# Softmax maxima by halves of the queries, and no drain between halves and batches, in a four-layer graph attention kernel

**Profiler page.** How to read it: one execution, slowest core, us unless ns; L and a number is a source line. 1 busy time by engine, 2 the same in 40 slices (tenths; PEclk the granted TensorE clock), 3 DMA queues, 4 the chain that set the end, 5 groups by cost and what they waited for, 6 DMA issues and landing times. The chain is left out here.

```text
span 5844.3 us, 78415 instructions
## 1 busy us (share of the span) xinstructions
PE 5207.4 (89%) x25344; PEld 2663.5 (46%) x25344; DVE 3805.6 (65%) x5502; ACT 2481.2 (42%) x2944; POOL 2620.7 (45%) x1363
## 2 busy tenths in 40 slices
PE   6999999999999988999999999788789999999997
PEld 3454544545354443444444444377634444444443
DVE  5756565756656526677766767377677767776774
ACT  2535444353535432444444444455424444344434
POOL 1425343342524333555665656300025555556556
PEclk7999999999999997999999999899879999899988
DMA  4223132222223103323232332233223232313230
GB/s 122 72 74 84 49 89 68 66 81 61 82 74 85 40 29 84 80 63 98 68 99 62 88 89 69 83 109 119 83 80 92 55 92 66 97 55 91 66 91 28
DMA packets 333026, 450.51 MB, mean 77 GB/s; under 512 B 62322, under 2 KB 226546, under 8 KB 332618
## 3 DMA queue, kind: packets, MB, share of 16 engines
q1 hardware_dynamic: 332618, 445.17, 27.3%
HBM read 222.89 MB, written 68.52 MB: 50 GB/s over the span
## 5 line engine op out<-in xcount | busy, mean ns | idle before, releaser
L1344 POOL TENSOR_TENSOR L_probs<-L_probs,L_edge_t 128x1024 f32<-128x1024 f32 x768 | 1876.0, 2443 | 2131.7 <-ACT L_probs L919 2124.8
L1096 DVE TENSOR_REDUCE L_max_part<-L_small 128x1 f32<-128x512 f32 x2880 | 1879.9, 685 | 979.0 <-PE L_small L623 946.3
L623 PE MATMUL L_small<-L_k_stack,L_q_stack 96*128 96x512 f32 (+1 forms) x2880 | 1393.6, 524 | 131.9 <-DVE L_max_part L1096 87.0
L919 ACT ACTIVATE L_probs<-L_big 128x1024 f32<-128x1024 f32 x768 | 786.3, 1024 | 1462.6 <-PE L_big L654 1461.9
L1141 DVE TENSOR_TENSOR L_probs<-L_big,L_edge_t 128x1024 f32<-128x1024 f32 x768 | 937.5, 1221 | 397.2 <-ACT L_big L919 390.5
L654 PE MATMUL L_big<-L_q_stack,L_k_stack 98*128 98x512 f32 (+1 forms) x3072 | 995.1, 437 | 122.4 <-DVE L_probs L1141 64.4
L623 PEld LDWEIGHTS L_small<-L_k_stack,L_q_stack 96*128 96x128 f32 (+1 forms) x2880 | 541.2, 197 | 943.7 <-DVE L_max_part L1096 504.7
L670 PE MATMUL L_pv<-L_probs,L_v 128*32 128x512 f32 x6144 | 900.5, 661 | 0.3
L676 PE MATMUL L_rowsum<-L_probs,ones 128*32 128x512 f32 x6144 | 858.7, 633 | 0.0
L919 ACT ACTIVATE L_big<-L_big 128x1024 f32<-128x1024 f32 x768 | 782.4, 1019 | 32.2 <-PE L_big L654 31.4
L654 PEld LDWEIGHTS L_big<-L_q_stack,L_k_stack 98*128 98x128 f32 (+1 forms) x3072 | 586.1, 203 | 431.5 <-DVE L_probs L1141 156.9
(11 more groups left out here) (128 smaller groups left out, 4534.4 us busy)
## 6 DMA issues: line engine op xcount, KB each, us to landing
L_edge_t<-adj_turned SPq DMA_DIRECT2D x256, 256.0 KB, 5.2
L_q_stack<-L_split_hi SPq DMA_DIRECT2D x384, 128.0 KB, 2.3
L_k_stack<-L_split_hi SPq DMA_DIRECT2D x384, 128.0 KB, 2.4
L_adj<-in_adj SPq DMA_DIRECT2D x128, 256.0 KB, 3.0
adj_turned<-L_edge_t SPq DMA_DIRECT2D x128, 256.0 KB, 2.1
L_adj<-in_adj SPq DMA_DIRECT2D x64, 512.0 KB, 3.6
L_q_stack<-L_split_lo SPq DMA_DIRECT2D x192, 128.0 KB, 2.4
L_k_stack<-L_split_lo SPq DMA_DIRECT2D x192, 128.0 KB, 2.4
```

The lines of the kernel that those rows point to most:

```text
L623: pe.matmul(tile[:, :], qs[g][0:k_max, h, c * P:(c + 1) * P], ks[g][0:k_max, h, mh * HALF:(mh + 1) * HALF], start=True, stop=True).then_in ...
L919: act.activation(out, tile[:, :], ACT.Exp).then_inc(exp_done, 1)
L1096: dve.tensor_reduce(max_part[:, h * NC + c, mh:mh + 1], tile[:, :], AX.X, ALU.max).then_inc(max_taken, 1)
L1344: pool.tensor_tensor(pr, pr, et[:, mc, None, nh * HALF:(nh + 1) * HALF].to_broadcast([P, 2, HALF]), ALU.mult).then_inc(probs_ready[0], 1)
```

**Starting point.**

| what | value |
|---|---|
| median of three runs | 5845.45 us (5836.92 to 5849.52) |
| the profiled execution | 5846.11 us, span 5844.3 us |
| TensorE matmul busy | 5207.4 us (89%) |
| VectorE busy | 3805.6 us (65%) |
| ScalarE busy | 2481.2 us (42%) |
| GpSimd busy | 2620.7 us (45%) |
| mean granted TensorE clock | 0.913 |

**Reference program.**

```python
scores = jnp.einsum('bihd,bjhd->bhij', Q, K) / jnp.sqrt(jnp.float32(hd))
scores = scores + (soul_bias + jnp.log(adjacency + EPS))[:, None, :, :]
attn = jax.nn.softmax(scores, axis=-1)
out = jnp.einsum('bhij,bjhd->bihd', attn, V).reshape(B, N, D)
return out + x
```

**Modification.** In L1 and L3 the maxima of the two halves of the queries have tables, rows and semaphores of their own. The last 24 units of a phase's own second half are scored in its own steps 0 to 5, and its rows are sent in step 6; the other 40 units belong to the next phase, whose first half is sent in step 13. L0 keeps all 64 units in the phase ahead, but the rows are sent in two halves. The last two steps' `attend` and `sum_probs` of a phase run in steps 0 and 1 of the next one (in L0 only between the two phases of a batch). In L1 and L3 `project_v` moves into steps 7 and 9 of the second phase, with two buffers of values; the closing addition of the residual moves from ScalarE (copy) and GpSimd (add) to one VectorE operation. The units of a step are dealt anew, with 16 or 12 of them in step 12 between the matmuls of the projection. The prologues load and project queries and keys first, do only 40 of 64 units in L1 and L3, and the transfers of the DMA queue are put into another order. The loops over batches are written out.

```diff
 
 X_TURNS = {6: ((0, 0), (0, 1)), 11: ((1, 0), (1, 1))}
 QK_STEP = 12
-MAX_STEPS = (4,) * QK_STEP + (8, 4, 4, 0)
-assert sum(MAX_STEPS) == MAX_UNITS
-CLOSE_STEPS = (7, 9)
-WEIGHT_LOADS = {"L0": (8, 8), "L1": (9, 0), "L3": (3, 3)}
-
-
-def prologue_jobs(turns_adj):
+V_STEPS = (7, 9)
+CLOSE_STEPS = (8, 10)
+MAX_STEPS = {"L0": ((0,) + (4,) * 7 + (3,) * 4 + (16, 4, 2, 2),) * 2,
+             "L1": ((4,) * 6 + (2, 4, 2, 4, 2, 2, 16, 2, 2, 4), (4,) * 7 + (2, 4, 2, 4, 4, 12, 2, 2, 4))}
+MAX_STEPS["L3"] = MAX_STEPS["L1"]
+assert all(sum(steps) == MAX_UNITS for pair in MAX_STEPS.values() for steps in pair)
+ROWS_STEP_L0 = STEPS - 1
+OWN_UNITS = 24
+OWN_ROWS_STEP, NEXT_ROWS_STEP = 6, 13
+for _steps in MAX_STEPS["L1"]:
+    assert sum(_steps[:OWN_ROWS_STEP]) >= OWN_UNITS
+    assert sum(_steps[:NEXT_ROWS_STEP]) >= OWN_UNITS + MAX_UNITS // 2
+WEIGHT_LOADS = {"L0": (6, 2, 8), "L1": (4, 5, 0), "L3": (2, 1, 3)}
+
+
+def prologue_jobs(is_l0):
 
     jobs = []
-    for v in range(MAX_UNITS // 2):
-        if turns_adj and v in (12, 14, 17, 19, 22, 24, 27, 29):
+    for v in range(MAX_UNITS // 2 if is_l0 else (MAX_UNITS - OWN_UNITS) // 2):
+        if v == 10:
+            jobs.append(("qk", 1))
+        if v == MAX_UNITS // 4 and not is_l0:
+            jobs.append(("rows", 0))
+        if is_l0 and v in (12, 14, 17, 19, 22, 24, 27, 29):
             jobs.append(("et", sum(what == "et" for what, _ in jobs)))
...
+def unit_of(u):
+
+    nh, h, c, mh = u // MAX_UNITS_HALF, u % MAX_UNITS_HALF // (2 * HC), u // 2 % HC, u % 2
+    return nh, h, nh * HC + c, mh
...
 
         def jobs_at(g, s, first, last):
+            nb, ng = (0, 1) if g == 0 else (1, 0)
+            final = g == 1 and last
             maxima, others = [], []
-            if g == 0:
-                if is_l0 and s < 8:
-                    others.append(("et", 0, 1, s))
-                nb, ng = 0, 1
-            else:
-                if last:
-                    return maxima, others
-                nb, ng = 1, 0
-            here = not (is_l0 and g == 0) or first
-            if here:
-                u0 = sum(MAX_STEPS[:s])
-                maxima = [("max", nb, ng, u) for u in range(u0, u0 + MAX_STEPS[s])]
-            if is_l0 and g == 1 and s >= 8:
-                others.append(("et", 1, 0, s - 8))
+            units = range(sum(max_steps[g][:s]), sum(max_steps[g][:s + 1]))
+            if not is_l0:
+                for u in units:
+                    if u < OWN_UNITS:
+                        maxima.append(("max", 0, g, u + MAX_UNITS - OWN_UNITS))
+                    elif not final:
+                        maxima.append(("max", nb, ng, u - OWN_UNITS))
+                if s == OWN_ROWS_STEP:
+                    maxima.append(("max_rows", 0, g, 1))
+                if s == NEXT_ROWS_STEP and not final:
+                    maxima.append(("max_rows", nb, ng, 0))
+            elif not final and (g == 1 or first):
+                maxima = [("max", nb, ng, u) for u in units]
+                if s == ROWS_STEP_L0:
+                    maxima.append(("max_rows", nb, ng, 0))
+            if is_l0 and g == 0 and s < NC:
+                others.append(("et", 0, 1, s))
+            if is_l0 and g == 1 and s >= NC and not last:
+                others.append(("et", 1, 0, s - NC))
...
                 others += [("ca", 1, 0), ("ca", 1, 1)]
-            if s == STEPS - 1 and here:
...
 
-            n = 6 if len(maxima) > 4 else 3
+            n = len(maxima) if len(maxima) > 8 else 6 if len(maxima) > 4 else 3
...
-                pe.wait_ge(max_loaded[g], (b + 1) * (2 * DMA))
                 for s in range(STEPS):
                     maxima, others = jobs_at(g, s, first, last)
+                    if s % NC == 0:
+                        pe.wait_ge(max_loaded[g][s // NC], (b + 1) * (2 * DMA))
                     score(b, g, s, 0)
                     score(b, g, s, 1)
...
                     if s >= LAG:
                         attend(b, g, s - LAG)
                         sum_probs(b, g, s - LAG)
+                    elif g == 1:
+                        attend(b, 0, STEPS - LAG + s)
+                        sum_probs(b, 0, STEPS - LAG + s)
+                    elif not (first or is_l0):
+                        attend(b - 1, 1, STEPS - LAG + s)
+                        sum_probs(b - 1, 1, STEPS - LAG + s)
                     second = second_jobs(maxima, others)
...
                     if s == QK_STEP and not last:
+                        between = [(b, j) for j in maxima[2:]]
+                        half = len(between) // 2
+                        project_qk(b + 1, g, 0, between[:half])
+                        project_qk(b + 1, g, 1, between[half:])
+                    if g == 1 and s in V_STEPS and not (last or is_l0):
                         between = [(b, j) for j in maxima[2:6]]
-                        project_qk(b + 1, g, 0, between[0:2])
-                        project_qk(b + 1, g, 1, between[2:4])
-                        second = second[len(between):]
+                        project_v(b + 1, V_STEPS.index(s), between)
                     if g == 0 and not (first or is_l0) and s in CLOSE_STEPS:
-                        close_half(b - 1, CLOSE_STEPS.index(s), False)
-                    for j in second:
+                        between = [(b, j) for j in maxima[2:6]]
+                        close_half(b - 1, CLOSE_STEPS.index(s), False, between)
+                    for j in second[len(between):]:
                         do_job(b, j)
-                attend(b, g, STEPS - 2)
-                sum_probs(b, g, STEPS - 2)
-                if g == 1 and not (last or is_l0):
-                    project_v(b + 1, 0)
-                attend(b, g, STEPS - 1)
-                sum_probs(b, g, STEPS - 1)
-                if g == 1 and not (last or is_l0):
-                    project_v(b + 1, 1)
-
-            def close_half(b, j, last):
+                if g == 1 and (is_l0 or last):
+                    for s in range(STEPS - LAG, STEPS):
+                        attend(b, 1, s)
+                        sum_probs(b, 1, s)
...
-            graph(0, True, False)
-            n_small_loop, n_big_loop = n_small, n_big
-            with pe.Fori(1, last_b) as b:
-                ring_readers(b)
-                graph(b, False, False)
-            assert (n_small - n_small_loop) % 2 == 0 and (n_big - n_big_loop) % 2 == 0
-            ring_readers(last_b)
-            graph(last_b, False, True)
+            for b in range(BATCH):
+                graph(b, b == 0, b == last_b)
 
 
...
+                    if g == 1 and s in V_STEPS and not (last or is_l0):
+                        copy_v(b + 1, V_STEPS.index(s))
                     if g == 0 and not (first or is_l0):
                         if s in CLOSE_STEPS:
-                            close_half(b - 1, CLOSE_STEPS.index(s))
+                            big_slot()
                         if is_l3 and s - 3 in CLOSE_STEPS:
                             y_norm(b - 1, CLOSE_STEPS.index(s - 3))
+                    if s == LAG - 1 and g == 1:
+                        copy_pv(b, 1)
+                    if s == LAG - 1 and g == 0 and not (first or is_l0):
+                        copy_pv(b - 1, 3)
                     if s == NC + LAG - 1:
                         copy_pv(b, 2 * g)
                     maxima, others = jobs_at(g, s, first, last)
...
+
+            def add_close(b, j):
+
+                if is_l1:
+                    dve.wait_ge(res_loaded[0], (b + 1) * DMA)
+                else:
+                    dve.wait_ge(c_biased, b * 2 + j + 1)
+                dve.wait_ge(c_made, b * C_TILES + j + 1)
+                dve.tensor_tensor(y[j], y[j], big_slot()[:, :].rearrange("p (c d) -> p c d", d=D), ALU.add
+                                  ).then_inc(out_ready if is_l1 else y_ready, 1)
 
```

More of the change, by code:

```diff
@@ L29 @@
 MAX_UNITS = GH * NC * 2
+MAX_UNITS_HALF = MAX_UNITS // 2
+ROWS = GH * HC
 LAG = 2
@@ L110, in attention_layer @@
         recip_bc = sb("recip_bc", [P, HALF])
[L111 to L114, removed]
+        row_sets = 1 if is_l0 else 2
+        rows = 2 * ROWS // row_sets
+        max_part = [sb(f"max_part{i}", [P, rows, 2]) for i in range(row_sets)]
+        neg_max = [sb(f"neg_max{i}", [P, rows]) for i in range(row_sets)]
+        max_hi = [sb(f"max_hi{i}", [rows, P], F32R) for i in range(row_sets)]
+        max_lo = [sb(f"max_lo{i}", [rows, P], F32R) for i in range(row_sets)]
         wq, wk, wv = (sb(f"w{c}", [P, KC, D]) for c in "qkv")
@@ L119, in attention_layer @@
             res = sb("residual", [P, NC, D])
+            y = [res[:, j * HC:(j + 1) * HC, :] for j in range(2)]
         if is_l1:
@@ L319, in stack @@
                     hi, lo = split_hi[which], split_lo[which]
                     for i, part in enumerate((hi, hi, lo) if which == 0 else (hi, lo, hi)):
[L321 to L328, removed]
```

(201 more changed lines are left out.)

322 lines of the change are left out of this document (140 added, 182 removed).

**Predicted.** The prediction took TensorE to bound L1 and L3. Savings of 250 us (borders of L1 and L3), 40 (L0) and 50 (prologues) made 5845 - 340, about 5,500 us, with 5,400 to 5,640 us in 8 cases of 10.

**After the run.** Run time went down by 6.5%.

The changed kernel takes 5,459.85 us (median of four runs, 5,457.47 to 5,468.4) against 5,841.18 us for the kernel before (5,835.37 to 5,849.52): a ratio of 0.9348, 95% interval 0.9335 to 0.9362, 381 us less. The profiled execution spans 5,459.7 us with a mean granted clock of 0.962 (0.913 before).

The account below looks back on a forecast made before the run.

Parts of the forecast that it names:

- the chain of maxima and rows: At phase borders, TensorE waits for turned maxima and rows' DMA, then the clock falls; about 10.5 us lost around one L1 border.
- attend as the filler of the border: At phase borders, attend fills the border while rows leave 8 to 12 us ahead of need; no separate size given.
- The borders of L1 and L3: In L1 and L3, 18 us a batch to be had, 288 us over 16 batches, of which 250 us were taken.
- the closing additions and the reciprocals: In L1 and L3, VectorE's added closing work and reciprocals close behind their DRAM trips: why 250 of 288 us were taken.
- L0: In L0, one border a batch loses 4.7 us, so about 40 us are saved over 8 batches.
- The prologues: In L1 and L3, 24 fewer units save 16 us each, half returning; with earlier projections about 50 us in all.
- The other side: Within phases, VectorE or second-half rows come late, TensorE idles at half clock, losing 10.5 us each: about 5,870 us; slower 0.04.

**Why the prediction was right, and where its terms were off.**

The forecast was 5,500 us (5,400 to 5,640), faster; measured were 5,460 us, 381 us less than before. Three words for what follows: a border is the end of one phase and the start of the next; the drain is the last two steps' attend, done between two phases before the next one scores; a unit is one piece of the extra scoring that the maxima need.

*The main cause* is that TensorE no longer pauses at the borders of phases, and so keeps its full clock. In L1 a window of 30 us around one border lost 10.5 us before (idle time and half clock together) and 1.6 us after; a batch fell from 184.4 to 170.6 us, of which 9.1 us are the same matmuls at a clock of 1.00 instead of 0.95 and 4.7 us idle time. The Trainium skill, in "TensorE: Matmul & The Clock Gate" under "HAM oscillation — how this bites in real kernels", says that waits between bursts drop the clock again and again, so that a wait costs more than its length. The trace of the kernel before agrees that the clock falls again at a border, but differs in that shorter pauses than those of the page's example were enough: 2.6 us after one of 1.80 us an attend took 1.95 instead of 1.06 us:

```profile
2922.88 0.28 PE L642 MATMUL L_small<-ident,L_neg_max 128*32 128x128 f32 x1 [1.80 <-DVE L_neg_max L1105]
...
2925.48 1.95 PE L670 MATMUL L_pv<-L_probs,L_v 128*32 128x512 f32 x8
```

*Two parts make that up, and the second needs the first.* The prediction put one price on the border: the chain of maxima and rows as the cost, with attend as the filler of the border once the chain is off the path. From the changed kernel with both parts undone in it (5,862 us), the maxima by halves alone bring 204 us (5,657 us with only the drain put back), attend across the border alone 26 us (5,836 us with only the whole maxima, sent in the last step, put back in L1 and L3), and both 402 us. With whole maxima, attend in the next phase's steps is of little use, because it stands behind a score that waits for the rows: TensorE waited 1.75 us for them at one border while an attend with finished products stood behind. With the drain, the rows are early, but for 10 us TensorE has nothing but scores and units, which wait for VectorE in pauses of up to 0.7 us, and it falls to half clock. So the forecast step that the chain leaves the path held, and attend as a filler was needed as well: with the drain alone put back, a batch of L1 takes 180.5 us, 9.9 of the 13.8 us gained. In putting the whole maxima back, 44 us of the 376 lie between the layers' starts and the projection of their first phases, mostly the 24 units that return to the prologues of L1 (27 us) and L3 (17 us); that run also undoes the 24 units in a phase's own steps, and TensorE waits 51 us in it for the next group's stack at the borders of L1, so the chain by itself is not split off further. Nor are the 402 us a share of the 381: with both parts undone, L1 and L3 take 25 and 61 us more than in the kernel before, and L0 75 us less. What the rest of the change, or the order that the undoing made, costs in L1 and L3 was not tried alone.

*The borders of L1 and L3* were put at 250 us: 18 us a batch over 16 batches, 288 us, less an allowance for the closing additions and the reciprocals. Measured are 202 us: L1 and L3 lose 142 and 138 us, less 42 and 35 us that they save ahead of their first projection. The size was too large. The sum counts 16 borders between batches where two layers of eight batches have 14 (15 us). And the allowance of 38 us seems small: in L1 and L3 TensorE now waits 71 us for the copies and additions behind the projections, the values and the closing, where it waited 16 us before. No run tries these alone.

*L0* was put at 40 us, one border of 4.7 us a batch. Measured are 78 us behind its first projection, about 12 us a batch (medians 262.8 and 250.9 us). The drain accounts for 4 us a batch (254.9 us with it put back). The other 8 were not tried alone; the trace shows TensorE's waits for the maxima's reductions down from 15.7 to 4.8 us over three batches, and the clock of these batches up from 0.94 to 0.98. This term looked at one border only, while the units were dealt anew for the whole batch; that this is where the other 8 us come from is not shown.

*The prologues* were put at 50 us. Measured from each layer's start to the projection in its first phase they give 23, 42 and 35 us in L0, L1 and L3, 101 us in all; 44 of them are the 24 units, by the run with the whole maxima put back. L0's 23 us were not named in the forecast. Together 202 + 78 + 101 = 381 us: one term was 48 us too large and two were 38 and 51 us too small, so that the sum came within 41 us of the 340 forecast is in part luck.

*The other side*, VectorE or the second half's rows coming late within the phase, did not come about: VectorE is busy 138 of 170.6 us in a batch of L1, and TensorE waits for rows only once in the changed kernel, 3.8 us in the first batch of L0. The loops written out had no term in the sum; alone they brought the kernel before from 5,843 to 5,837 us.

**What to carry to other kernels.**

A border between two pipelined phases costs by its chain and by its refilling at once, and taking away one of them can bring almost nothing (26 us) or half (204 us) of what both bring (402 us in this kernel); price them together, and count the clock with the pause. Work that is to fill a wait must stand ahead of the waiting instruction in the engine's own program. When work is moved to another phase, look at what it reads: the units that came to stand in the first steps of a phase were those whose stack was already loaded, and without that the same order took 6,315 us.

**What the runs showed that was not expected.**

- A queue of transfers that is issued in order held TensorE up for 16.2 us at a time: with the whole maxima put back and the units ordered by halves (6,315 us), the first head's stack of queries and keys stood behind the rows and six loads of the adjacency, the second head's behind sums that were not yet copied, and 527 us of waits (354.9 + 171.8) came of it.
- The clock is not the same in two executions of the same work: L0's instructions are unchanged in the kernel that had whole maxima put back in L1 and L3, and yet the layer took 2,080.9 us there and 2,071.7 in the changed kernel; a batch at a clock of 0.96 took 253.0 us, one at 0.99 took 248.8. A difference of 9 us over L0 is therefore not read as an effect.
- The clock fell behind short pauses: with the drain put back, no pause at the border shown is longer than 0.67 us, and the granted clock of the two windows there is 0.95 and 0.88. In the changed kernel, pauses still add up to 8.7 us a batch of L1, at a clock of 1.00.
